# A twelve-stage decoder on eight cores: no drains at the programs' ends, no repeated waits

**Profiler page.** The page is one execution under the profiler, slowest core; times in us unless marked ns, Lnnn a source line. Parts: engine busy times, 40 slices in busy tenths (PEclk is TensorE's granted clock), DMA queues, the critical chain, the costliest instruction groups (busy, mean ns, idle before and its releaser), DMA issues.

```text
span 467.5 us, 8369 instructions; the slowest of 8 cores (460.0 to 467.5 us)
## 1 busy us (share of the span) xinstructions
PE 389.0 (83%) x2884; PEld 310.0 (66%) x2884; DVE 334.1 (71%) x955; ACT 233.1 (50%) x660; POOL 127.2 (27%) x223
## 2 busy tenths in 40 slices
PE   2388977989999899987468797899999999878845
PEld 2246556766878778866256554588988898866613
DVE  3987878767968666599885568455476465689787
ACT  1346666368766667697232469572321212432432
POOL 4234120149003350123545334100010003122443
PEclk9877978999999999999765889889999999999956
DMA  7700310005000000200170004400500004000000
GB/s 197 247 1 1 66 37 2 0 2 181 3 0 1 2 1 0 86 1 2 38 223 1 1 1 126 146 1 0 181 1 1 1 1 106 0 3 0 1 1 22
DMA packets 10239, 19.75 MB, mean 42 GB/s; under 512 B 2518, under 2 KB 6646, under 8 KB 9686
## 3 DMA queue, kind: packets, MB, share of 16 engines
q1 hardware_dynamic: 9008, 18.23, 12.6%
q10 hardware_dynamic: 1190, 0.99, 0.9%
HBM read 18.95 MB, written 0.26 MB: 41 GB/s over the span
## 4 chain that ended last, share of the span: by engine, by line
PE 58%; DVE 20%; ACT 11%; issue 5%; DMA 2%; POOL 1%; POOLq 1%; ACTq 1%; DVEq 1%; SPq 0%
PE bank L866 5%; PE bank L854 4%; PE bank L855 4%; PE bank L1129 4%; PE bank L1119 4%; PE bank L1216 4%; PE bank L1139 4%; PE bank L615 3%; PE bank L1160 3%; PE bank L1199 3%; PE bank L602 3%; ACT l1a_e L1295 2%; PE bank L632 2%; DMA w_rows<-in_rows 2%; PE bank L1177 2%
## 5 line engine op out<-in xcount | busy, mean ns | idle before, releaser
L899 ACT ACTIVATE l2f_sg<-bank 128x256 f32<-128x256 f32 x32 | 11.6, 382 | 25.7 <-PE bank L855 25.7
L948 DVE TENSOR_TENSOR l2f_h<-l2f_sg,bank 128x256 f32<-128x256 f32 x32 | 12.8, 418 | 15.0 <-ACT l2f_sg L899 14.8
L1295 ACT ACTIVATE l1a_e<-bank,l1a_top 128x128 f32<-128x128 f32 x64 | 18.1, 423 | 4.7 <-DVE l1a_top L1390 4.7
L855 PE MATMUL bank<-l2f_xT,l2f_w_l2f_w 128*128 128x256 f32 x64 | 19.9, 395 | 0.0
L854 PE MATMUL bank<-l2f_xT,l2f_w_l2f_w 128*128 128x256 f32 x64 | 19.7, 391 | 0.0
L866 PEld LDWEIGHTS bank<-l2f_w_l2f_w,l2f_h 128*128 128x128 f32 x128 | 18.3, 195 | 1.9 <-DVE l2f_h L948 0.5
L866 PE MATMUL bank<-l2f_w_l2f_w,l2f_h 128*128 128x128 f32 x128 | 18.8, 279 | 0.4 <-DVE l2f_h L948 0.3
L705 ACT ACTIVATE l2x_e<-l2x_e,l2x_top 128x77 f32<-128x77 f32 x64 | 16.7, 349 | 1.8 <-DVE l2x_top L742 1.7
L1392 DVE TENSOR_TENSOR l3a_w<-bank,w_const 128x512 f32<-128x512 f32 x16 | 10.2, 684 | 9.3 <-PE bank L1160 9.1
L1295 ACT ACTIVATE l1x_e<-bank,l1x_top 128x77 f32<-128x77 f32 x64 | 15.1, 365 | 3.0 <-DVE l1x_top L1390 3.0
L705 ACT ACTIVATE l0x_e<-bank,l0x_top 128x77 f32<-128x77 f32 x64 | 14.6, 357 | 2.9 <-DVE l0x_top L742 2.8
(11 more groups left out here) (520 smaller groups left out, 1242.6 us busy)
## 6 DMA issues: line engine op xcount, KB each, us to landing
l2x_fb<-in_fside SPq DMA_DIRECT2D x4, 616.0 KB, 9.4
l2f_w_l2f_w<-in_l2f_w SPq DMA_DIRECT2D x1, 2048.0 KB, 10.9
w_l1a_qkv<-in_l1a_qkv SPq DMA_DIRECT2D x1, 1536.0 KB, 10.7
l1x_w_l1x_wkv<-in_l1x_wkv SPq DMA_DIRECT2D x1, 1024.0 KB, 8.7
l2f_w_l2f_w<-in_l2f_w SPq DMA_DIRECT2D x1, 1024.0 KB, 13.0
l1f_w_l1f_wide<-in_l1f_wide SPq DMA_DIRECT2D x1, 960.0 KB, 6.8
w_l1a_out<-in_l1a_out SPq DMA_DIRECT2D x1, 512.0 KB, 12.2
w_l1f_w<-in_l1f_w SPq DMA_DIRECT2D x2, 256.0 KB, 11.5
```

The lines of the kernel that those rows point to most:

```text
L855: pe.matmul(pu(c, p)[0:m, :], wu, res.xT[:, p, :], start=True, stop=True).then_inc(hidden_done[p], 1)
L1295: last = act.activation(e[:, p, h, :], scores_in(p, c)[:, h - h0, :], ACT.Exp, bias=top[:, p, h:h + 1])
```

**Starting point.**

| | before |
|---|---|
| device time, median of 3 runs | 467.22 us (467.1 to 467.45) |
| profiled execution, span of its slowest core (core 2) | 467.5 us |
| spans of the 8 cores | 460.0 to 467.5 us |
| instructions | 8369 |
| PE busy | 389.0 us (83%) |
| DVE busy | 334.1 us (71%) |
| ACT busy | 233.1 us (50%) |
| POOL busy | 127.2 us (27%) |
| chain that ended last: PE, DVE, ACT | 58%, 20%, 11% |
| the same: issue, DMA | 5%, 2% |
| PE granted clock, 220 to 260 us | 0.70 |
| PE granted clock, 300 to 365 us | 0.97 |

**Computes.**

```python
x = _layernorm(x + _L0_attn_ref(x, ...))                   # l0a
x = _layernorm(x + _L0_xattn_ref(x, ctx_1024, mask, ...))  # l0x
x = _layernorm(x + _L0_ffn_ref(x, ...))                    # l0f: 8 experts, best 2, and a shared one
x = _layernorm(x + _L1_attn_ref(x, ...))                   # l1a: windowed, ternary weights
x = _layernorm(x + _L1_xattn_ref(x, ctx_1024, ...))        # l1x
x = _layernorm(x + _L1_ffn_ref(x, ...))                    # l1f: quantized
x = _layernorm(x + _L2_attn_ref(x, ...))                   # l2a: kernelized
x = _layernorm(x + _L2_xattn_ref(x, ctx_1024, ctx_1024, fside, ...))  # l2x
x = _layernorm(x + _L2_ffn_ref(x, ...))                    # l2f: 8 experts, best 2
x = _layernorm(x + _L3_attn_ref(x, ...))                   # l3a: linear, causal
x = _layernorm(x + _L3_xattn_ref(ctx_1024, x, ...))        # l3x
x = _layernorm(x + _L3_ffn_ref(x, ...))                    # l3f: quantized, gated
```

**Change tried.** Three things are changed. The drain at the end of every program, which counted `done` up, is gone, and the semaphores `done` with it. SyncE now waits for the last row of x that the stage writes. And waits for loads, for `x_written` and for `cleared` go through `once`, which emits one only if this engine has not already waited for that semaphore at that value or a higher one; the `nop` behind the wait for `cleared` is left out with its wait.

```diff
@@ Core
-        self.done = {e: nc.alloc_semaphore(f"done_{e}") for e in COMPUTE}
+        self.passed = {}
+
+    def once(self, eng, semaphore, value):
+
+        key = (id(eng), semaphore.num)
+        if self.passed.get(key, 0) >= value:
+            return False
+        self.passed[key] = value
+        eng.wait_ge(semaphore, value)
+        return True
@@ Core.wait_load
-        eng.wait_ge(*self.loaded[group])
+        self.once(eng, *self.loaded[group])
@@ Stage.on
-            self.ends[engine] = parts + max([s.ends.get(engine, 0) for s in self.core.stages[:-1]], default=0)
@@ Stage.gated
-            if self.freed_by >= 0:
-
-                eng.wait_ge(self.core.cleared, self.freed_by + 1)
+            if self.freed_by >= 0 and self.core.once(eng, self.core.cleared, self.freed_by + 1):
                 eng.nop(nofuse=True)
             yield from steps
             yield
-            eng.drain().then_inc(self.core.done[engine], 1)
@@ Stage.wait_written
-        eng.wait_ge(self.core.x_written[index % WRITERS], index // WRITERS * B + n)
+        self.core.once(eng, self.core.x_written[index % WRITERS], index // WRITERS * B + n)
@@ sync_program
     for stage in core.stages[:-2]:
-        for engine, value in stage.ends.items():
-            sp.wait_ge(core.done[engine], value)
+        stage.x_is_written(sp, B - 1)
```

More of the change, by code:

```diff
@@ L208, in __init__ @@
         self.core, self.nc, self.name, self.index, self.grouped = core, core.nc, name, len(core.stages), grouped
-        self.sems, self.loads, self.transfers, self.bytes, self.ends = [], [], [], 0, {}
+        self.sems, self.loads, self.transfers, self.bytes = [], [], [], 0
         self.written_sem = core.x_written[self.index % WRITERS]
```

**Forecast.** Bound by turns: TensorE, busy 83%, in middle stages, VectorE's chain near 220 to 250 us and after 420 us. Terms 2.0 + 0.7 + 0.4 + 0.1 = 3.2 us, three quarters taken, 2.4 us: 464.8 us, range 462.3 to 467.3 us.

**After the run.** Faster: a run takes 1.7% less time than it did.

The changed kernel takes 459.25 us (median of 4 runs, 458.28 to 460.77) against 467.2 us: a ratio of 0.983, with an interval from 0.9807 to 0.9853. It is faster by about 8 us, where 464.8 us was forecast. Its profiled execution took 460.77 us, and the span of that execution's slowest core, core 2 again, is 459.0 us.

A forecast was written before the change was run, and what follows sets the result against it.

The forecast's parts named there:

- The few PE drains that fall into PE-bound stages: TensorE's drains in stages that TensorE bounds: removing the few that fall there should give about 0.7 us more.
- The drains on VectorE, 2.0 us: Eight VectorE drains on the chain, each hiding a bubble of 0.2 to 0.3 us: about 2.0 us gained.
- GpSimd's drain near the end gives nothing: The 0.62 us GpSimd drain near the end is the chain's name for the awaited power operation; removing it gives nothing.
- The left-out waits, 0.4 us: Each left-out wait costs 51 ns in PE's sequencer, mostly while it runs ahead; some ten on the path, 0.4 us.
- SyncE's earlier loads, 0.1 us: Earlier start matters only for the l2a weights, on the chain: 0.1 us; all other loads have slack.
- Taking three quarters of the sum: Discount on the summed 3.2 us, since engines then meet other waits: 2.4 us.
- the clock as a danger: Shifted instructions queue badly or a clock falls in another stretch: about 468.5 us; slower by over 0.2% given 0.06.

**Why the prediction was wrong.**

It had the direction and the kind of cause right, and undersized the gain: 2.4 us forecast, about 8 us measured, with the measured time of 459.25 us outside the range of 462.3 to 467.3 us. The parts below are told by the median of the eight cores' spans, the median core, which gained 7.5 us; each is good to about a microsecond. The main cause of the measured outcome is the drains. With all 120 put back into the changed kernel, the median core kept only 2.4 us of 7.5 us, and with those of TensorE and VectorE alone put back it ran 459.9 us against 454.9 us on the same chip, 5.0 us slower.

- **"The few PE drains that fall into PE-bound stages should give about 0.7 us more": this is the step that failed.** TensorE's drains alone put back took about 3.4 us of the gain. One of them costs 0.33 us (from start to start of the same two groups of matmuls in layer 3's self-attention: 2.21 us with the drain, 1.88 us without), so 0.7 us allows for two and 3.4 us is about ten of the thirty. Of the kernel before, the profile's page said that PE was 83% busy and 58% of the chain, and each of PE's programs ends in one. What they cost stands under "issue", not under the drain's name. These are all of PE's waits of that kind behind a drain on core 7 of the kernel before (where PE waited: us in total, times, longest us):

```profile
PE bank L1177 <- issue: 0.7, 2, 0.4
...
PE bank L316 <- issue: 0.5, 1, 0.5
...
PE bank L640 <- issue: 0.3, 1, 0.3
PE bank L866 <- issue: 0.3, 1, 0.3
PE bank L1160 <- issue: 0.3, 1, 0.3
...
PE bank L647 <- issue: 0.3, 1, 0.3
...
PE bank L2285 <- issue: 0.2, 1, 0.2
```

  That is eight places with 2.4 us of idle time; on the other cores it is six to eight. In the changed kernel PE has one such wait in all, of 0.2 us at 13 us on one core. Some twelve more drains leave 0.1 us between groups of matmuls that otherwise overlap by up to 0.2 us.
- **The drains on VectorE, 2.0 us.** Measured about 1.3 us with them alone put back. The bubble was sized rightly, the count was not what the chain shows: it passes through VectorE's drain at eleven places, not eight. Where the drain stood behind the operation of the last stage that writes l3f_h, the next one began 0.98 us after that operation's start (451.60 to 452.58 us), and in the changed kernel 0.67 us after:

```profile
442.74 0.75 DVE L2320 SCALAR_TENSOR_TENSOR l3f_h<-bank,l3f_f,l3f_sg 128x512 f32<-128x512 f32 x1 [0.21 <-ACT l3f_sg L2302]
443.41 0.28 DVE L1693 TENSOR_SCALAR l3f_q_t<-w_x,l3f_q_scale 128x128 f32<-128x128 f32 x1
```

  That is 0.31 us for one drain against the 0.3 us of the prediction. But the first of the two lines now waits 0.21 us for ScalarE, where the kernel before had no wait. Removed bubbles can turn into other waits; that this is why eleven of them gave 1.3 us is not shown.
- **GpSimd's drain near the end gives nothing.** This held. In the changed kernel the chain has a piece of the same 0.62 us at the same place, now under L2585, the end of the whole kernel. In both, it is the time of the power operation that x's last write waits for; this is the chain, and behind it GpSimd's own row of that operation:

```profile
455.37 0.22 POOL l3f_n_ve L1661
455.59 0.04 issue
455.63 0.62 POOLq L2585
456.25 0.03 issue
456.27 0.35 DVE w_x L1669
```

```profile
455.67 0.57 POOL L1663 TENSOR_TENSOR l3f_n_rstd<-l3f_n_ve,w_const 128x1 f32<-128x1 f32 x1
```

- **The left-out waits, 0.4 us.** With all of them put back beside the changed kernel on one chip, the median core lost 0.5 us, about as forecast. With the drains in place they were worth more: leaving them out took the median core from 464.0 to 462.3 us on one chip, 1.7 us. This dependence was not foreseen.
- **SyncE's earlier loads, 0.1 us.** Alone in the kernel before, the new wait gave 0.7 us in the median core. That is small, as forecast, though the loads of l0f now start 20.6 us earlier. Why it is not nearer 0.1 us stays open.
- **Taking three quarters of the sum.** The discount had the wrong sign: the parts taken one at a time (3.4, 1.3, 0.5 and 0.7 us) add up to 5.9 us, and the whole gave 7.5 us. The prediction named the clock as a danger only. Here the shorter waits kept it up: before the change PE stood idle for 2.03 us in the cross-attention of layer 0 and 7 of 8 cores then fell to 0.50 of full clock for some us; after it PE idles 1.29 to 1.49 us there, and no core falls. On core 7 this alone is 1.46 us (3.34 against 1.88 us for the same matmuls). With only TensorE's and VectorE's drains present the wait was 1.75 us and 3 of 8 cores fell.

Put on one after the other, the parts reach the whole: SyncE's new wait 0.7 us, then the waits left out beside the drains 1.7 us, then the drains of TensorE and VectorE 5.0 us, 7.4 us of 7.5 us. The first two are from one chip and the third is from another. What stays open: GpSimd's drains were not put back alone, the clock was not held up by itself with the drains in place, and so the share of the gain that comes through the clock is measured on single cores only.

**What to carry to other kernels.**

Price a drain by the bubble behind it and count it wherever its engine has ready work queued, most of all on TensorE: 0.33 us each here, though the chain of waits did not name one of them and their own records, of up to 3.7 us before the change, say nothing about it. Where order on an engine and a last write already prove that a stage is over, let the waiting engine wait for that write and leave the drains out. Look for the idle stretches of TensorE just long enough to cost it its clock, since delays of several engines meet in them: on core 7 here, 0.73 us less of idle time came with 1.46 us less for the matmuls behind it. Repeated waits are worth removing, but last: putting them back cost 0.5 us once the drains were gone. And do not add up parts that were measured one at a time, since the same waits were worth 1.7 us beside the drains.

**What the runs showed of the hardware that was not expected.**

- The clock's answer to one idle stretch was graded over the cores: 0, 0, 3 and 7 of 8 cores fell behind idle times of 1.3 to 1.5, 1.5, 1.75 and 2.0 us in front of the same matmuls (the changed kernel, and with the drains of TensorE, of TensorE and VectorE, and of all engines). The idle time is not the only thing that decides it: with ScalarE's drains alone it was 1.56 to 1.80 us and 2 cores fell, with the repeated waits back one core fell behind 1.51 us, and in the kernel before one did not fall behind 2.02 us.
- One stage, l2f, stood at two levels: in the changed kernel 45.5 to 45.7 us on five cores, whose clock stayed at 1.00, and 48.6 us on three, whose clock fell. A median over cores can jump between such levels by more than the change is worth.
- A drain's record on TensorE was 2.83 us long for 0.26 us of idle time.
- The same kernel before had a median core of 464.7, 461.5 and 462.4 us on three chips, a spread of 3.2 us, more than any single part of this change but TensorE's drains. The shares of a change this size have to be taken on one chip.
